# Window attention and dynamic convolution: constants in two lots, border rows on GpSimd, no filling products in three setups

## The edit

Eleven constants are issued first on ScalarE's queue; the other eight, the sixteen bias loads and the store of zeros move to SyncE, behind a semaphore of their own. VectorE prepares the norms after the statistics and no longer in their middle. The two full border rows are written by GpSimd, ahead of its multiplication of group 3, and VectorE's column additions wait for that multiplication. ScalarE issues half of the taps of block 1. In `head` the value product comes before the last transpose, and its fillers are gone, as are the four calls (eight products) ahead of the three inner convolutions; the start has 38 filling calls and not 34. The last setup keeps its own.

```diff
 WARM_CONV = 8
-WARM_NEXT = 4
-WARM_START = 34
+WARM_NEXT = 0
+WARM_START = 38
...
-        CONST_DMAS = 19
+        CONST_DMAS, REST_DMAS = 11, 8
...
                 load_slab(0, r, r)
+
+            def rest(dst, src):
+                sp.dma_start(dst, src).then_inc(s_rest, 16)
+
+            for a, t in enumerate((bn_gamma, bn_beta, bn_mean, bn_var)):
+                rest(bnp[:, a, :], t.partition_broadcast(C))
+            rest(tokm[:], tok_mask)
+            rest(w1s[:], w1T)
+            rest(b2s[:], b2.rearrange("(c t) -> c t", c=C))
+            rest(cb[:], cbias.rearrange("(c o) -> c o", o=1))
+            sp.wait_ge(s_rel, 16 * WS)
+            for w in range(2):
+                for yq in range(WS):
+                    src = rel[:, :, WS - 1 - yq:2 * WS - 1 - yq, :].rearrange("x h r k -> x h (r k)")
+                    q0 = N * w + WS * yq
+                    sp.dma_start(s[0][q0:q0 + WS, 0:HEADS, :], src).then_inc(s_bias, 16)
+            sp.wait_ge(s_cleared, 2)
+            sp.dma_start(toep.rearrange("c k a t -> (c k a t)").rearrange("(p n) -> p n", p=P),
+                         area[:, 4 * GN:4 * GN + TOEP // P]).then_inc(s_zero, 16)
             sp.wait_ge(s_xn, KU)
...
                         sp.wait_ge(s_cmm, GROUPS * b + TC // GC * (n - TB + 1))
-                    load_taps(sp, n, range(WS))
+                    load_taps(sp, n, range(WS // 2 if n == 1 else WS))
                 if not last:
...
                 nc.gpsimd.memset(v[i][:], 0.0)
+            nc.gpsimd.memset(zcol[:], 0.0)
             nc.gpsimd.memset(kcol[:], 0.0).then_inc(s_cleared, 1)
+            pool.wait_ge(s_cleared, 3)
...
+            def full_rows(b):
+
+                pool.wait_ge(s_mrow, b + 1)
+                pool.wait_ge(s_by, 32 * ROWS * (b + 1))
+                for i, (part, by) in enumerate(((slice(0, BLK), 0), (slice(P - BLK, P), BY - 1))):
+                    wait_past(pool, s_rows, 2 * b + i)
+                    nc.gpsimd.tensor_tensor(x1[part, by, :, 1:BX],
+                                            mrow[part, 2, :].unsqueeze(2).broadcast_to([BLK, C, BX - 1]),
+                                            zcol[part, 0:1].unsqueeze(2).broadcast_to([BLK, C, BX - 1]),
+                                            ALU.add).then_inc(s_rows, 1)
+
             def head(b):
...
                 sub_max(3, n + 3)
+                pool.wait_ge(s_sub, n + 4)
+                full_rows(b - 1)
+                pool.wait_ge(s_rows, 2 * b)
                 mult(3, n + 3)
...
                     next_groups(b + 1)
+                else:
+                    full_rows(b)
...
                 load_taps(act, 0, range(WS // 2, WS))
+                evac_v(ua + 2, 0)
                 evac_pt(2 * ua + 3)
-                evac_v(ua + 2, 0)
                 evac_ot(ua + 1, 1)
-                full_rows(b - 1)
...
                 pad.then_inc(s_rowpad, 1)
-
-            def full_rows(b):
-                for part, by in ends:
-                    pad = nc.scalar.activation(x1[part, by, :, 1:BX],
-                                               mrow[part, 2, :].unsqueeze(2).broadcast_to([BLK, C, BX - 1]), ACT.Copy)
-                pad.then_inc(s_rowfull, 1)
...
                     pads(b)
-                    full_rows(b)
                     act.wait_ge(s_toep[0], 16 * (b + 1))
+                act.wait_ge(s_toep[1], 16 * (b + 1))
+                load_taps(act, 1, range(WS // 2, WS))
                 for g in range(1, GROUPS, 2):
...
             const(idn[:], ident)
+            const(wp[0:C, :], proj_wT)
+            const(pbrow[:], proj_b.partition_broadcast(P))
+            assert n == CONST_DMAS
             act.dma_start(s[1][:, 0:4, :], a_mask.rearrange("v p k -> p v k")).then_inc(s_bias, 16)
                 act.dma_start(rel[xq].rearrange("h r k -> (h r) k"), src).then_inc(s_rel, 16)
-            const(wp[0:C, :], proj_wT)
-            const(pbrow[:], proj_b.partition_broadcast(P))
-            for a, t in enumerate((bn_gamma, bn_beta, bn_mean, bn_var)):
-                const(bnp[:, a, :], t.partition_broadcast(C))
-            const(tokm[:], tok_mask)
-            const(w1s[:], w1T)
-            const(b2s[:], b2.rearrange("(c t) -> c t", c=C))
-            const(cb[:], cbias.rearrange("(c o) -> c o", o=1))
-            assert n == CONST_DMAS
-            act.wait_ge(s_rel, 16 * WS)
-            for w in range(2):
-                for yq in range(WS):
-                    src = rel[:, :, WS - 1 - yq:2 * WS - 1 - yq, :].rearrange("x h r k -> x h (r k)")
-                    q0 = N * w + WS * yq
-                    act.dma_start(s[0][q0:q0 + WS, 0:HEADS, :], src).then_inc(s_bias, 16)
-            act.wait_ge(s_cleared, 2)
-            act.dma_start(toep.rearrange("c k a t -> (c k a t)").rearrange("(p n) -> p n", p=P),
-                          area[:, 4 * GN:4 * GN + TOEP // P]).then_inc(s_zero, 16)
+            gn_square(0)
+            gn_sqrt(0)
             act.wait_ge(s_sqv, 1)
             nc.scalar.activation(bns[:, 0, :], bns[:, 0, :], ACT.Sqrt).then_inc(s_sqs, 1)
-            gn_square(0)
-            gn_sqrt(0)
             act.wait_ge(s_cleared, 3)
+            act.wait_ge(s_qkbias, 3)
             for i in range(2):
...
                 for j in range(3):
-                    tt(qkb[:, j:j + 1], qkm[:, j:j + 1], qkvb[:, min(j, 1):min(j, 1) + 1], ALU.mult)
+                    tt(qkb[:, j:j + 1], qkm[:, j:j + 1], qkvb[:, min(j, 1):min(j, 1) + 1], ALU.mult).then_inc(s_qkbias, 1)
+                dve.wait_ge(s_rest, 16 * REST_DMAS)
                 ts(bns[:, 0, :], bnp[:, 3, :], EPS, None, ALU.add).then_inc(s_sqv, 1)
...
                     invert(3, n + 3)
+                    dve.wait_ge(s_p, n + 4)
                 dve.wait_ge(s_mrow, b + 1)
...
                 nc.vector.bn_stats(bnst[:, i, :], x1_flat[0:C, CHUNK * i:CHUNK * (i + 1)]).then_inc(s_bnst, 1)
-                if i == CHUNKS // 2:
-                    set_up_norms()
             gn_aggregate(0, link)
             gn_hand_over(0)
+            set_up_norms()
             dve.wait_ge(s_gnok, 1)
...
                 attend(1, n + 1, ua, 0)
-                warm_up(3)
+                warm_up(0)
                 hidden(b - 1)
                 attend(0, n + 2, ua + 1, 1)
-                warm_up(3)
+                warm_up(0)
                 keys(ua + 3, 1, 3)
-                transpose(3, n + 3, 2)
                 pe.wait_ge(s_qk, 2 * (ua + 4))
                 val(ua + 2, 2)
+                transpose(3, n + 3, 0)
                 attend(1, n + 3, ua + 1, 1)
...
                 pe.wait_ge(s_colpad, b + 1)
-                pe.wait_ge(s_rowfull, b + 1)
+                pe.wait_ge(s_rows, 2 * (b + 1))
                 pe.wait_ge(s_qk, 2 * (UNITS * (b + 1) + ahead))
...
```

More of the change, by code:

```diff
@@ L120, in conv_preact_kernel @@
         passed = sb("passed", [P, 1])
+        zcol = sb("zcol", [P, 1])
         bnst = sb("bnst", [C, CHUNKS, 6])
@@ L168, in conv_preact_kernel @@
         s_onesrow = sem("ones_row_set")
+        s_qkbias = sem("qk_bias_ready")
+        s_rest = sem("late_constants_loaded")
         s_pass = sem("slab_waited")
+        s_rows = sem("border_rows_filled")
         s_setup = sem("setup_step")
@@ L172, in conv_preact_kernel @@
             ("gn_step", "gn_grouped", "gn_var", "gn_sqrt", "gn_ready")]
-        s_gnst, s_gnsqd, s_rowfull, s_bnst, s_yrmm, s_yrow = [sem(n) for n in
-            ("gn_moments", "gn_means_squared", "rows_filled", "chunk_moments", "yrow_multiplied", "yrow_ready")]
+        s_gnst, s_gnsqd, s_bnst, s_yrmm, s_yrow = [sem(n) for n in
+            ("gn_moments", "gn_means_squared", "chunk_moments", "yrow_multiplied", "yrow_ready")]
         s_xn, s_qkmm, s_qk, s_vmm, s_v = [sem(n) for n in
```

## The computation

```python
# x is (4, 96, 128, 128) float32
def forward(x):
    x = x + attention(group_norm(x))       # 32 groups of 3 channels
    return x + dyn_conv(group_norm(x))

def attention(x):                          # shifted windows of 8x8, 6 heads of 16
    xw = windows(roll(x, (-4, -4)))        # 256 windows of 64 tokens a sample
    q, k, v = split(xw @ qkv_w.T + qkv_b)
    a = softmax(q * scale @ k.T + bias_table[index] + edge_mask)
    return roll(unwindow((a @ v) @ proj_w.T + proj_b), (4, 4))

def dyn_conv(x):                           # a 7x7 depthwise kernel made from x itself
    y = relu(batch_norm(mean(x, (h, w)) @ w1.T))
    w = (y @ w2.T + b2).reshape(b, c, 7, 7)
    return depthwise(x, w, pad=3) + bias
```

## The kernel as it stood

| | |
|---|---|
| median of three runs | 1522.87 us |
| profiled execution's own time | 1519.87 us |
| its span | 1518.1 us |
| PE (TensorE) busy | 1413.6 us (93%), 21474 instructions |
| DVE (VectorE) busy | 1200.7 us (79%) |
| ACT (ScalarE) busy | 1089.4 us (72%) |
| POOL (GpSimd) busy | 892.2 us (59%) |
| granted TensorE clock, mean | 0.965 |

### Profiler output for the unedited kernel

The page is one execution under the profiler, slowest core; times in us unless marked ns, Lnnn a source line. Parts: engine busy times, 40 slices in busy tenths (PEclk is TensorE's granted clock), DMA queues, the critical chain, the costliest instruction groups (busy, mean ns, idle before and its releaser), DMA issues.

```text
span 1518.1 us, 52338 instructions
## 1 busy us (share of the span) xinstructions
PE 1413.6 (93%) x21474; PEld 908.3 (60%) x21474; DVE 1200.7 (79%) x2047; ACT 1089.4 (72%) x1864; POOL 892.2 (59%) x842
## 2 busy tenths in 40 slices
PE   8489999999989999999998999999998999999796
PEld 3156666665676666666565666665566666666465
DVE  2569999988658999988755999998865888888644
ACT  0258888888458888888545888888745888888434
POOL 1258888876207787777202878887610888888200
PEclk9589999999999999999998999999999999999898
DMA  9112323322564222212545223331256211121355
GB/s 221 36 33 66 80 79 88 98 51 49 128 175 119 81 74 79 76 49 55 117 114 171 71 79 86 98 81 45 59 126 184 78 43 43 43 58 44 69 122 175
DMA packets 95208, 134.44 MB, mean 89 GB/s; under 512 B 18808, under 2 KB 68184, under 8 KB 94168
## 3 DMA queue, kind: packets, MB, share of 16 engines
q1 hardware_dynamic: 85696, 128.52, 32.6%
q10 hardware_dynamic: 9368, 3.95, 1.1%
HBM read 78.02 MB, written 27.70 MB: 70 GB/s over the span
## 4 chain that ended last, share of the span: by engine, by line
PE 76%; DVE 6%; issue 5%; ACTq 3%; ACT 3%; SPq 2%; DMA 2%; POOL 2%; DVEq 0%; POOLq 0%
PE ps_t L1070 12%; PE ps_s L1057 9%; PE ps_o L1083 8%; PE ps_vy L1036 8%; PE ps_qk L1040 8%; PE ps_qk L1046 7%; PE ps_vy L1089 7%; PE ps_t L1234 4%; SPq L272 2%; PE ps_qk L1234 2%; PE ps_vy L1095 2%; PE ps_o L1234 2%; PE ps_t L1252 2%; PE ps_t L1101 2%; ACTq L661 1%
## 5 line engine op out<-in xcount | busy, mean ns | idle before, releaser
L379 POOL TENSOR_TENSOR area<-area,mx 128x768 f32<-128x768 f32 x256 | 376.8, 1472 | 284.4 <-DVE mx L798 283.9
L384 POOL TENSOR_TENSOR area<-area,rc 128x768 f32<-128x768 f32 x256 | 383.9, 1500 | 97.4 <-DVE rc L806 97.1
L793 DVE TENSOR_TENSOR area<-ps_s,bias 128x768 f32<-128x768 f32 x256 | 243.6, 951 | 101.4 <-PE ps_s L1057 99.1
L505 ACT ACTIVATE area<-ps_t 128x768 f32<-128x768 f32 x256 | 207.3, 810 | 149.5 <-PE ps_t L1070 138.1
L798 DVE TENSOR_REDUCE mx<-area 128x12 f32<-128x768 f32 x256 | 243.8, 952 | 8.6
L1083 PEld LDWEIGHTS ps_o<-area,v 128*32 128x32 f32 x6144 | 126.2, 111 | 195.5 <-issue 194.0
L802 DVE TENSOR_REDUCE sm<-area 128x12 f32<-128x768 f32 x256 | 241.5, 943 | 1.8 <-ACT area L501 1.3
L1070 PE MATMUL ps_t<-idn,area 128*128 128x128 f32 x1536 | 226.1, 284 | 16.3 <-POOL area L384 7.4
L501 ACT ACTIVATE area<-area 128x768 f32<-128x768 f32 x256 | 213.5, 834 | 3.6 <-POOL area L379 3.4
L486 ACT ACTIVATE kk<-ps_qk,qkb,qkm 96x512 f32<-96x512 f32 x256 | 184.3, 768 | 25.6 <-PE ps_qk L1040 14.7
L1070 PEld LDWEIGHTS ps_t<-idn,area 128*128 128x128 f32 x1536 | 166.4, 142 | 46.5 <-issue 16.6
(11 more groups left out here) (153 smaller groups left out, 1804.3 us busy)
## 6 DMA issues: line engine op xcount, KB each, us to landing
x<-x SPq DMA_DIRECT2D x64, 408.0 KB, 5.2
out<-x SPq DMA_DIRECT2D x60, 384.0 KB, 4.9
slab<-in_x SPq DMA_DIRECT2D x32, 576.0 KB, 6.8
chunk<-in_x SPq DMA_DIRECT2D x96, 192.0 KB, 2.4
area<-toep SPq DMA_DIRECT2D x96, 128.0 KB, 3.3
slab<-toep SPq DMA_DIRECT2D x80, 128.0 KB, 3.4
x<-in_x SPq DMA_DIRECT2D x8, 768.0 KB, 15.3
slab<-in_x SPq DMA_DIRECT2D x32, 192.0 KB, 6.3
```

The lines of the kernel that those rows point to most:

```text
L379: nc.gpsimd.tensor_tensor(s[i % 4], s[i % 4], mx[i % 4][:].unsqueeze(2).broadcast_to([P, GH, N]), ALU.subtract).then_inc(s_sub, 1)
L384: nc.gpsimd.tensor_tensor(s[i % 4], s[i % 4], rc[i % 4][:].unsqueeze(2).broadcast_to([P, GH, N]), ALU.mult).then_inc(s_p, 1)
L793: tt(s[i % 4].rearrange("p (e j a) k -> p e j (a k)", e=2, a=2), ps_s[:, :, 0:2 * P].rearrange("p j (e n) -> p e j n", e=2), term, ALU.add ...
```

## Timing with the edit

Change in run time: -0.78%.

The changed kernel took 1508.39 us (median of 12 runs, 1504.98 to 1513.16) against 1522.5 us (12 runs, 1513.75 to 1525.09) for the kernel before in the same comparison: ratio 0.9922, 95% interval 0.9904 to 0.9941, which is 9 to 15 us faster. The profiled execution took 1507.46 us, its span is 1505.7 us. The prediction was 1503 us, in a range of 1496 to 1511.

The account below looks back on a forecast made before the run. The start was taken as bound by VectorE's constants wait and ScalarE's DMA issues, then the bias; inner setups by fillers, then taps. 1522.9 - 16 - 4.5 + 0.5 = 1503 us, range 1496 to 1511.

Parts of the forecast that it names:

- the setup terms together: Setups between attention and convolution: minus 4.5 us for the three inner ones, plus 0.5 us for the last.
- The start: First 80 us: statistics end near 32 us instead of 48, first bias addition at 52 instead of 68.26, minus 16 us.
- the next limit: Start, after the square: sixteen bias issues on SyncE from about 35.5 us land near 49, four additions end near 51.
- The three inner setups: Setups before the inner convolutions: of 4 us about 1.5 is left each, minus 4.5 us for three.
- the tail: Eight closing fillers (4.33 us) after the scores, ending at 388.35; taps let the convolution start no earlier than about 384.
- the normalisation: Group 3 in the inner setups: 3.96 us against 1.47 beside VectorE's column additions, which now wait for it; minus 2 us.
- the clock: Inner convolutions without fillers start at half clock: first group 3.68 us against 1.8, some 2.4 us with the next two.
- GpSimd's border rows: Inner setups: rows of about 2.8 us each may hold up VectorE's short operations ahead of the taps, plus 1.5 us.
- The last setup: Setup before the last convolution: keeps its fillers, plus 0.5 us.

## Looking back

### Why the prediction was right on the whole, and where its steps missed

The main cause of the gain is the start. The kernel before with the changed start alone ran at 0.9931 of before (interval 0.9905 to 0.9957), the whole change at 0.9922 (0.9904 to 0.9941) and, in a second comparison, at 0.9925. All the rest, taken together, brought nothing that could be measured. The forecast of 1503 us was 5 us too low. That 1508.39 us still lies inside its range of 1496 to 1511 is the size of the start and some luck: the setup terms together were forecast at minus 4 us, and with the slower first convolution groups the traces give plus 5. Start and setups by themselves make minus 9 us, which would be 1513, outside; some 3 us more came from attention and convolution, and the forecast had no term for them.

**The start, forecast as minus 16 us: right in kind, 1.7 us too much.** The first bias addition moved from 68.26 to 53.97 us, 14.3 us. The forecast named both holds, VectorE's 18.63 us wait for the last of nineteen constants and ScalarE's DMA issues until 48.9 us, and let the square of the means follow ScalarE. Both go back to one queue: the last constant was issued by ScalarE at 36.88 us, behind 22.26 us of bias rows, and VectorE's statistics ended at 48.26 us, 0.6 us before ScalarE was free. With the norms moved behind the statistics and nothing else, VectorE's wait was still 7.69 us and its reduction came at 39.53 us, the square stayed at 50.32, and the time was 1.0013 of before (interval 0.999 to 1.0036). So VectorE's wait alone is worth nothing while the issues stand; the issues moved alone were not run, and how much they would bring alone stays open. The size of the forecast was off at the next limit. The bias was forecast to land near 49 us and landed at 51.97, since the eight issues of bias rows ended at 34.64 and not at 33, and the sixteen loads that wait for those rows began at 39.38, not at 35.5. TensorE was ready at almost the same moment, 53.48 us, so an earlier bias alone would have gained at most half a microsecond.

**The three inner setups, forecast as minus 4.5 us: the parts were named, the sizes were not.** From the moments (VectorE's reduction of the sample's sums) to the first convolution product they measure 24.0, 23.7 and 24.0 us, against 24.4, 25.9 and 23.0 before: minus 1.5 us in sum, less than the 3 us by which kernels with the same setup code differ. The slower first product groups (2.57 to 3.09 us, not 1.99) add 2.7 us. The forecast took the eight fillers for a tail that could be cut back to 384 us, when the taps had landed. It left out ScalarE's border rows, which the convolution waits for and which ended at 386.37 us: only 2 us of fillers stood behind the last real wait. Its own terms don't give its result either: a gain of 4 us from the tail and 2 from the normalisation, less 1.5 for the border rows and 2.4 for the clock, is 2.1 us a setup, and it took 1.5.

What the fillers cost depends on what stands beside them. Put back into the changed kernel, they made the three setups 5.1, 4.8 and 5.2 us longer, and the total rose to 1.0045 of before (interval 1.0025 to 1.0064). So taking them out is worth some 15 us in the new arrangement. That amount was first lost: with the fillers in, the other setup edits had made each inner setup 4.8 to 6.3 us longer than in the kernel with the new start alone (29.2, 28.6, 29.2 against 22.8, 22.9, 24.4). In the old arrangement, where ScalarE writes the border rows last, the fillers run beside those rows: with the new start alone the rows ended at 372.29 us and the convolution started at 372.69. Without the fillers the convolution waited 2.50 us for ScalarE, started 22.0 to 24.1 us after the moments, and the total did not move clear of noise.

**GpSimd's border rows, forecast as plus 1.5 us a setup: a mechanism found, and too small.** Their length was right (2.6 us each, forecast 2.8). While they ran, VectorE's addition of `b2` took 1.47 to 2.29 us for 0.21, and the copy into the expanded kernel 2.52 for 0.62, so the taps left 4 us late. With the rows made to wait for the expanded kernel, both were back at 0.21 and 0.62 us, which shows the cause. It gained 3.6 us in the last setup and nothing in the inner ones, because there the rows stand on a second path as well, ahead of GpSimd's normalisation and the column additions that wait for it. The total was 0.9953 of before (interval 0.9931 to 0.9975), no better than the whole change. A third term was not in the forecast: ScalarE computes nothing for 5.89 us, in its order behind the wait for the stored kernel and its own four tap issues (2.84 us), and TensorE's attention product waits 2.90 us for its copies. The column additions end at 373.48 us and the convolution starts at 374.43, so this costs at most 1 us.

In the Trainium skill, the page "SBUF — State Buffer", section "Who interferes with whom", says that GpSimd and VectorE share one pair of ports, which the earlier instruction holds until it ends, that a VectorE operation with two SBUF inputs contends for it and a plain copy can, and that a reduction does not. The trace agrees: the addition started at 359.68 ended at 361.97, just past the end of GpSimd's first row operation at 361.90, and with the rows after the expanded kernel a reduction over 128x768 beside them kept its 0.94 us.

**The last setup, forecast as plus 0.5 us: wrong size.** It went from 18.67 to 22.64 us, plus 4.0. It keeps its fillers and has no attention beside it, so the whole delay of the taps shows: the expanded kernel was complete 12.86 us after the moments and not 9.39, 3.5 us of the 4.0.

**The clock, forecast as a cold first group: right in kind, the price too high.** In the kernel before, with fillers, TensorE had a granted clock of 1.00 from 367 to 380 us in the first inner setup, and 0.74 and 0.85 in the two stretches up to the convolution. Without them TensorE stood idle for 1.9 us ahead of the hidden layer's product at 355.5 us; its clock was 0.63 on average from 353.5 to 360 us, then 0.50 (the lower of its two levels, 1.2 GHz) until the convolution, and 0.92 over the first 8 us of that. The first group took 2.57 to 3.09 us and not the 3.68 that the forecast went by, so it cost 0.6 to 1.1 us; the forecast had 2.4 us with the two groups behind it. The three inner convolutions as a whole are 0.6 us longer each. In the Trainium skill, the page "TensorE: Matmul & The Clock Gate", section "What's actually happening", says the low level is the default and activity lifts it; that is what these stretches show.

Added up over the whole trace: the start and attention give minus 16.5 us, of which 14.3 are there at the first bias addition, the inner setups minus 1.5, the last setup plus 4.0, the convolutions plus 1.2 (their slower first groups alone plus 2.7), and the end of the kernel plus 0.4: minus 12.4 us, the difference of the profiled spans (1518.1 and 1505.7). The 2.2 us that attention gives beyond the start have no cause shown. In attention, kernels with the changed start and the same attention code lie between 1136.5 and 1142.1 us.

### What to carry to other kernels

Before a wait is taken for the cause, look at what the next engine in line was doing: an engine that issues DMAs computes nothing meanwhile. Here VectorE waited and ScalarE issued until nearly the same moment, and shortening VectorE's wait alone gained nothing. Filling products cost nothing where they run beside the work that is waited for, and all of their time where they stand behind it; when other work is moved, ask again which it is. Work given to GpSimd is not free for VectorE, even when GpSimd has idle time: put it where VectorE has no two-input operations or copies on the path.

### What was not expected of the hardware

DMA issues took very unequal times while x was loading: most 0.45 us, but `w1s` 6.84 us on SyncE, the mask 6.88 on ScalarE, and eight bias row loads 17.27 together, where the same eight took 22.26 in the kernel before. One of the eight alone took 11.08 us, and 14.51 before. The engine behind them computes nothing for that time.

Two operations on VectorE that use little data (96x49 and 96x896) can cost 4 us together beside a GpSimd operation on only 32 partitions: the wait goes with the length of the operation that holds them up, 2.6 us, not with their own.
